# A pair-product tower over 39 embedding tables: a fifth streamed table for the last quad, and the last tile's first layer in two halves

## The diff under test

For quad 3 five tables are streamed and not four, so GpSimd makes 128 gathers and not 132. The new table's three VectorE strips and 20 ScalarE rows stand in step 3, its split and lookup in step 4. The last strip of the first table moves from before to behind the pair products of step 0. With five lookups in a step the places between the first layer's parts are 2, 3, 4, 6, 7. The last tile's first layer is cut into two halves of 256 outputs, each with its own ReLU, transposes, high and low parts and second-layer products.

```diff
--- before.py
+++ after.py
@@ -79,7 +79,7 @@
 ROWS_FROM = 4
 STREAM_ROWS = -(-12500 // STREAM_LOW)
 
-STREAMED = (0, 0, 3, 4)
+STREAMED = (0, 0, 3, 5)
 X = max(STREAMED)
 
 STRIPS = ((0, 26), (26, 46), (46, 72), (72, STREAM_ROWS))
@@ -149,14 +149,16 @@
 STEP_UNITS = {2: [(NQ + i, 2) for i in range(STREAMED[2])], 4: [(NQ + i, 3) for i in range(STREAMED[3])]}
 
 
-VECTOR_STRIPS = {0: ([(0, 0), (0, 2)], [(0, 3)], [(1, 0), (1, 2)]),
+VECTOR_STRIPS = {0: ([(0, 0), (0, 2)], [], [(0, 3), (1, 0), (1, 2)]),
                  1: ([(1, 3)], [], [(2, 0), (2, 2)]),
                  2: ([(2, 3)], [], [(3, 0), (3, 2)]),
-                 3: ([(3, 3)], [], [])}
+                 3: ([(3, 3)], [], [(4, 0), (4, 2), (4, 3)])}
 SCALAR_STRIPS = {0: [(0, 0, 20), (1, 0, 4)], 1: [(1, 4, 20), (2, 0, 8)], 2: [(2, 8, 20), (3, 0, 12)],
-                 3: [(3, 12, 20)]}
-
-SPLITS = {1: ([0], [], [1]), 2: ([], [2], []), 3: ([], [], [3])}
+                 3: [(3, 12, 20), (4, 0, 20)]}
+
+LOOK_AT = ((2, 4, 6, 7), (2, 3, 4, 6, 7))
+
+SPLITS = {1: ([0], [], [1]), 2: ([], [2], []), 3: ([], [], [3]), 4: ([], [4], [])}
 
 
 def build(nc, ids, ids_T, dense, tables, small_rows, stream_rows, coef, const, w1, w2, b2, w3, rows_of_2, out):
@@ -265,8 +267,10 @@
             return columns[:, :].rearrange("p (k t b) -> p k t b", k=2, t=TT)[:, :, t, :]
 
 
-        last_h1_ps = h1_ps
         last_h1T_ps = looked_ps[:, :].rearrange("p (k b) -> p k b", b=P)
+
+        PARTS = [(0, slice(0, M1)), (1, slice(0, M1 // 2)), (1, slice(M1 // 2, M1))]
+        last_h1_parts = [h1_ps[0][:, :], h1_ps[1][:, 0:N1 // 2], zt_ps[0][:, 0:N1 // 2]]
         last_h2_ps = [sel_ps[:, 0:N2], zt_ps[1][:, 0:N2]]
 
         def h1_slot(h1, t):
@@ -681,9 +685,11 @@
                                                in1=h1_hi[:, part].bitcast(f32),
                                                op0=ALU.max, op1=ALU.subtract).then_inc(h1_lo_made, 1)
 
-            def last_h1_low(t):
-                dve.wait_ge(last_hi_made, t + 1)
-                nc.vector.tensor_tensor(h1_slot(h1_lo, t), last_h1T_ps, h1_slot(h1_hi, t).bitcast(f32),
+            def last_h1_low(part):
+                dve.wait_ge(last_hi_made, part + 1)
+                t, chunks = PARTS[part]
+                nc.vector.tensor_tensor(h1_slot(h1_lo, t)[:, chunks, :], last_h1T_ps[:, chunks, :],
+                                        h1_slot(h1_hi, t)[:, chunks, :].bitcast(f32),
                                         ALU.subtract).then_inc(last_lo_made, 1)
 
             def last_y(t):
@@ -758,11 +764,11 @@
                         pairs(g + 1, nxt, 1, first, last)
                     zt_low_of(1)
                     rows_out(g, reduce=True)
-                    for t in range(TT):
-                        last_h1_low(t)
-                        if t > 0:
-                            last_y(t - 1)
-                    last_y(TT - 1)
+                    last_h1_low(0)
+                    last_h1_low(1)
+                    last_y(0)
+                    last_h1_low(2)
+                    last_y(1)
                     return
                 sum_strips(begin)
                 if (g + 1, 0) not in ROW_TURNS.values():
@@ -780,8 +786,9 @@
                 split_tables(split_pairs)
                 kept_of(2, 3)
                 pairs(g + 1, nxt, 1)
+                kept_of(3, 4)
                 h1_low(g, 1)
-                kept_of(3, 4)
+                kept_of(4, 5)
                 for c in range(3):
                     zt_low(g + 1, nxt, c)
                 sum_strips(end)
@@ -931,8 +938,8 @@
                 strips_of(1, 4)
                 hots(3, 4)
                 strips_of(2, 4)
+                hots(4, 5)
                 h1_high(g, 1)
-                hots(4, 5)
                 if late:
                     zt_high_of(0)
                 else:
@@ -953,13 +960,14 @@
                     place_looked(numbers[0][1], back_ps, min(lanes), column, len(lanes), 3 + with_units.index(g))
                 if late:
                     zt_high_of(1)
-                    for t in range(TT):
-                        act.wait_ge(last_h1_done, t + 1)
-                        nc.scalar.activation(h1_rows[:, t, :], last_h1_ps[t][:, :], ACT.Relu).then_inc(
+                    for part, (t, chunks) in enumerate(PARTS):
+                        columns = slice(chunks.start * P, chunks.stop * P)
+                        act.wait_ge(last_h1_done, part + 1)
+                        nc.scalar.activation(h1_rows[:, t, columns], last_h1_parts[part], ACT.Relu).then_inc(
                             last_h1_made, 1)
-                        act.wait_ge(last_h1T_done, t + 1)
-                        nc.scalar.activation(h1_slot(h1_hi, t), last_h1T_ps, ACT.Copy).then_inc(
-                            last_hi_made, 1)
+                        act.wait_ge(last_h1T_done, part + 1)
+                        nc.scalar.activation(h1_slot(h1_hi, t)[:, chunks, :], last_h1T_ps[:, chunks, :],
+                                             ACT.Copy).then_inc(last_hi_made, 1)
                 if g < ROWS_FROM:
                     act.wait_ge(y_done, g + 1)
                     nc.scalar.activation(y[:, g * TT:(g + 1) * TT], h2_ps[:, 0:TT], ACT.Copy).then_inc(y_made, 1)
@@ -1158,26 +1166,32 @@
                                                 stop=(k == n_chunks - 1 and (a, b) == terms[-1]))
                 return last
 
-            def last_first_layer(t, chunks):
+            def last_first_layer(part, chunks):
+                t, outputs = PARTS[part]
+                columns = slice(outputs.start * P, outputs.stop * P)
                 pe.wait_ge(zt_lo_made, 3 * (STEPS - 1) + 3 * t + chunks[-1] // 2 + 1)
-                last = by_rows(last_h1_ps[t][:, :], (zt_hi, zt_lo), (w1_hi, w1_lo), K1, chunks, t)
+                last = by_rows(last_h1_parts[part], (zt_hi, zt_lo),
+                               (w1_hi[:, :, columns], w1_lo[:, :, columns]), K1, chunks, t)
                 if chunks[-1] == K1 - 1:
                     last.then_inc(last_h1_done, 1)
 
-            def last_turn(t):
-
-                pe.wait_ge(last_h1_made, t + 1)
-                if t > 0:
-                    pe.wait_ge(last_lo_made, t)
-                for k in range(M1):
+            def last_turn(part):
+                t, chunks = PARTS[part]
+                pe.wait_ge(last_h1_made, part + 1)
+                if part:
+                    pe.wait_ge(last_lo_made, part)
+                for k in range(chunks.start, chunks.stop):
                     last = nc.tensor.transpose(last_h1T_ps[:, k, :], h1_rows[:, t, k * P:(k + 1) * P],
                                                ident[:, :])
                 last.then_inc(last_h1T_done, 1)
 
-            def last_second_layer(t):
-                pe.wait_ge(last_lo_made, t + 1)
-                by_rows(last_h2_ps[t], (h1_hi, h1_lo), (w2_hi, w2_lo), M1, range(M1), t).then_inc(
-                    last_h2_done, 1)
+            def last_second_layer(part):
+                t, chunks = PARTS[part]
+                pe.wait_ge(last_lo_made, part + 1)
+                last = by_rows(last_h2_ps[t], (h1_hi, h1_lo), (w2_hi, w2_lo), M1,
+                               range(chunks.start, chunks.stop), t)
+                if chunks.stop == M1:
+                    last.then_inc(last_h2_done, 1)
 
             def step(g):
 
@@ -1217,10 +1231,8 @@
                 pe.wait_ge(zt_lo_made, 3 * (g + 1))
                 for n in range(1, 2 * M1):
                     first_layer(n // 2, n % 2)
-                    if n in (2, 4, 6):
-                        look(n // 2 - 1)
-                    if n == 2 * M1 - 1:
-                        look(3)
+                    if n in LOOK_AT[found > QT]:
+                        look(LOOK_AT[found > QT].index(n))
                 if not late:
                     pe.wait_ge(z_made, TT * (g + 2))
                     pe.wait_ge(dense_copied, g + 2)
@@ -1251,9 +1263,13 @@
                     last_first_layer(1, range(0, 3))
                     last_turn(0)
                     last_first_layer(1, range(3, K1))
+                    last_first_layer(2, range(0, 3))
                     pe.wait_ge(rows_added, TT * (STEPS - 1 - ROWS_FROM))
                     last_second_layer(0)
                     last_turn(1)
+                    last_first_layer(2, range(3, K1))
+                    last_second_layer(1)
+                    last_turn(2)
                 if g < ROWS_FROM:
                     pe.wait_ge(h2_made, M2 * (g + 1))
                     for t in range(TT):
@@ -1262,7 +1278,7 @@
                                                     w3_sb[:, m:m + 1], start=(m == 0), stop=(m == M2 - 1))
                     last.then_inc(y_done, 1)
                 if late:
-                    last_second_layer(1)
+                    last_second_layer(2)
 
             def turn_features(c):
```

## The program it belongs to

```python
# ids: 2048 x 39; tables: 39 of 1000, 1250, 12500 or 125000 rows x 64
e = jnp.stack([tbl_0[ids[:, 0]], ..., tbl_38[ids[:, 38]]], axis=1)   # 2048 x 39 x 64
s = jnp.sum(e, axis=-1)                                              # 2048 x 39
z = s[:, _ROW] * s[:, _COL]                                          # all 741 pairs i < j
h = jnp.concatenate([z, dense_ctx], axis=1)                          # 2048 x 757
h = jnp.maximum(h @ W_top1 + b_top1, 0.0)                            # 757 x 512
h = jnp.maximum(h @ W_top2 + b_top2, 0.0)                            # 512 x 256
y = h @ W_top3                                                       # 256 x 1
```

## Baseline

| | before |
|---|---|
| time, median of 3 runs | 200.44 us (200.38 to 202.27) |
| the profiled execution: its time / its span | 200.2 us / 198.4 us |
| PE (TensorE matmul) busy | 175.7 us (89%) |
| DVE (VectorE) busy | 131.0 us (66%) |
| ACT (ScalarE) busy | 92.3 us (47%) |
| POOL (GpSimd) busy | 134.0 us (68%) |
| indirect gathers | 132, mean 1009 ns, about 0.3 us of issue between two |
| granted TensorE clock | full in all 40 slices |

### One profiled run, no edit

How to read it: one execution, slowest core, us unless ns; L and a number is a source line. 1 busy time by engine, 2 the same in 40 slices (tenths; PEclk the granted TensorE clock), 3 DMA queues, 4 the chain that set the end, 5 groups by cost and what they waited for, 6 DMA issues and landing times.

```text
span 198.4 us, 3398 instructions
## 1 busy us (share of the span) xinstructions
PE 175.7 (89%) x1223; PEld 138.7 (70%) x1223; DVE 131.0 (66%) x225; ACT 92.3 (47%) x309; POOL 134.0 (68%) x140
## 2 busy tenths in 40 slices
PE   0949799999999769699899689999999999999973
PEld 0723244453545339599899678999987998998862
DVE  2274557955699959969879868683387356356624
ACT  3554354544885355558748734643424314211330
POOL 3777777777778877877777877787788777750000
PEclk9999999999999999999999999999999999999999
DMA  5967999999968616987928811111111111110000
GB/s 162 322 214 231 359 325 374 387 353 335 281 177 316 201 25 191 361 342 248 406 80 281 304 21 26 30 22 26 30 26 20 30 20 26 30 26 0 0 3 2
DMA packets 12230, 32.81 MB, mean 165 GB/s; under 512 B 3310, under 2 KB 4694, under 8 KB 11062
## 3 DMA queue, kind: packets, MB, share of 16 engines
q1 hardware_dynamic: 7846, 28.20, 41.5%
q0 software_dynamic: 4224, 4.33, 9.7%
q10 hardware_dynamic: 144, 0.07, 0.1%
HBM read 32.51 MB, written 0.08 MB: 164 GB/s over the span
## 4 chain that ended last, share of the span: by engine, by line
POOL 61%; issue 19%; PE 15%; DMA 3%; DVE 2%; ACT 0%
POOL rows L502 61%; PE h_ps L1156 6%; PE h_ps L1117 4%; DMA ids_sb<-in_ids 1%; PE sel_ps L1156 1%; DMA rows<-in_tbl,ids_sb 1%; PE zt_ps L1156 1%; PE zt_ps L1093 1%; DVE z L657 0%; PE looked_ps L1173 0%; PE zt_ps L1107 0%; DVE h_lo L686 0%; ACT h_hi L961 0%; DVE s L628 0%; DVE kept L695 0%
## 5 line engine op out<-in xcount | busy, mean ns | idle before, releaser
L502 POOL DMA_INDIRECT rows<-in_tbl,ids_sb x132 | 133.2, 1009 | 42.3 <-issue 39.9
L1117 PE MATMUL h_ps<-zt_hi,w_hi 128*128 128x256 f32 x168 | 47.3, 282 | 1.3 <-DVE zt_lo L665 1.3
L1117 PE MATMUL h_ps<-zt_lo,w_hi 128*128 128x256 f32 x168 | 46.9, 279 | 0.0
L1117 PE MATMUL h_ps<-zt_hi,w_lo 128*128 128x256 f32 x168 | 46.8, 279 | 0.0
L1117 PEld LDWEIGHTS h_ps<-zt_hi,w_hi 128*128 128x128 f32 x168 | 31.6, 188 | 2.8 <-issue 2.4
L1117 PEld LDWEIGHTS h_ps<-zt_lo,w_hi 128*128 128x128 f32 x168 | 31.5, 188 | 0.4
L1117 PEld LDWEIGHTS h_ps<-zt_hi,w_lo 128*128 128x128 f32 x168 | 31.5, 188 | 0.0
L622 DVE SCALAR_TENSOR_TENSOR kept<-low_spread,const_sb,h_ps 96x512 f32<-96x512 uint8 (+1 forms) x24 | 17.6, 741 | 7.3 <-PE h_ps L1018 7.2
L593 DVE TENSOR_REDUCE strip_sums<-piece 128x26 f32<-128x1664 f32 x12 | 22.0, 1876 | 0.0
L835 ACT ACTIVATE onehot<-a_ps 128x512 fp32r<-128x512 f32 x25 | 14.9, 595 | 15.0 <-PE a_ps L1009 14.4
L879 ACT ACTIVATE piece<-piece 128x64 f32<-128x64 f32 x80 | 19.2, 247 | 0.2 <-DMA piece<-in_stream 0.2
(11 more groups left out here) (133 smaller groups left out, 316.4 us busy)
## 6 DMA issues: line engine op xcount, KB each, us to landing
piece<-in_stream SPq DMA_DIRECT2D x12, 832.0 KB, 7.1
piece<-in_small SPq DMA_DIRECT2D x9, 1024.0 KB, 15.1
piece<-in_stream SPq DMA_DIRECT2D x4, 640.0 KB, 7.3
rows<-in_tbl,ids_sb POOLq DMA_INDIRECT x132, 2.8
piece<-in_w SPq DMA_DIRECT2D x2, 768.0 KB, 19.2
low_spread<-low_dram SPq DMA_DIRECT2D x6, 192.0 KB, 8.8
low_spread<-low_dram SPq DMA_DIRECT2D x3, 256.0 KB, 17.4
piece<-in_w SPq DMA_DIRECT2D x1, 512.0 KB, 14.8
```

What stands on the lines that cost most here:

```text
L502: nc.gpsimd.indirect_dma_start(out=rows[:, slot, t, f * D:(f + 1) * D], out_offset=None, in_=tables[f], in_offset=bass.IndirectOffsetOnAxi ...
L1117: last = nc.tensor.matmul(out_ap, lhs[a][:, k, m * P:(m + 1) * P], rhs[b][:, k * NB:(k + 1) * NB], start=(k == 0 and (a, b) == terms[0]), ...
```

## Expected

TensorE was taken to bound the kernel from 120 us. From 200.44 us, plus 0.9 work and 1.0 stalls, less 0.3 gathers and 0.6 tail, it summed to 201.4 us; predicted 201.3 us, range 199.4 to 202.9.

## Timing with the edit

The edit cost 3.5% of the run time.

The changed kernel took 207.78 us (median of 4 runs, 206.10 to 208.91); the kernel before, on the same chips, 201.36 us (median of 4, 200.38 to 204.12). The ratio is 1.035, with a 95% interval of 1.029 to 1.041: slower by 3.5%, some 7 us. Every ratio in this document leaves out runs that took over 1.5% longer than the fastest run of the same kernel (here the one of 204.12 us), while the medians are of all runs.

The account below looks back on a forecast made before the run.

Parts of the forecast that it names:

- the price of the fifth table: In TensorE's step 4: 0.9 us of added work plus 1.0 us of stalls.
- The gathers that were saved: Quad 3, GpSimd: four fewer gathers of about 1.25 us shorten a chain TensorE hardly waits for; 0.3 us back.
- The moved strip: First table's last strip, step 0: leaves VectorE's sum unchanged, so it was given nothing.
- The fifth lookup: TensorE, step 4: one one-hot product, two for the selection and a collection, four passes of about 0.23 us, 0.9 us.
- the collection: TensorE, step 4: one of the fifth table's four passes, about 0.23 us.
- The closer looks: Step 4, behind first-layer parts 2, 3, 4, 6, 7: TensorE stalls about 0.7 us at the third, 0.3 us at the second.
- The three new strips: VectorE, about 5.4 us: fit into its waits behind step 3, the longest 2.8 us, and leave it barely late.
- The halved tail: Last tile: part of the second layer runs under ScalarE and VectorE; net 0.6 us back.

## Review

### Why the prediction was wrong

The forecast was 201.3 us with a range up to 202.9 us; measured were 207.78 us, 3.5% above the kernel before. The step that failed is the price of the fifth table: the forecast put it at 1.9 us (0.9 us of work and 1.0 us of stalls, both in TensorE's step 4), and it cost 4.3 us over steps 3, 4 and 5. This is the main cause. With the strip of the first table put back in its old place and the fifth table kept, the kernel still took 203.84 us, 2.1% above before (1.1 to 3.1%), and its steps 3, 4 and 5 took 51.72 us where the kernel with only the preparations for a fifth table took 47.45 us. What the forecast left out is a wait for ScalarE's strip of the new table in step 3 (1.2 to 1.4 us) and most of the product that collects its result (0.84 us and not 0.23). The gathers that were saved had held TensorE up by only 0.3 us.

The rest of the loss is less firmly explained. The moved strip, forecast at nothing, brought one wait of 2.4 us of TensorE. By itself that came out nearly even (steps 0 to 2: 47.15 us for 46.97), but in three traces TensorE's clock fell to half behind it, at a price of 1.7 us. That the move brought the fall is suggested by these traces and not shown.

1. *TensorE bounds the kernel from 120 us, and four gathers fewer give back only 0.3 us.* Right in size. GpSimd worked 5.7 us less and nothing of that size came back. Step 5, where the kernel before waited for a gather, takes 15.20 us there and 14.85 and 14.87 us in two other four-table kernels (the preparations alone, the moved strip alone), which did not wait there: 0.3 us. But TensorE did not bound the kernel before alone. The chain of work that ended last ran through GpSimd's gathers up to 162.7 us, where VectorE waited 0.38 us for one; its shares on the page, and that wait:

```profile
POOL 61%; issue 19%; PE 15%; DMA 3%; DVE 2%; ACT 0%
```

```profile
162.77 0.55 DVE L628 TENSOR_REDUCE s<-rows 128x6 f32<-128x384 f32 x1 [0.38 <-DMA rows<-in_tbl,ids_sb]
```

TensorE stood idle for 0.34 us behind that wait, so fewer gathers could give back no more there, while work added to TensorE counted nearly in full.

2. *The fifth lookup costs TensorE four passes, 0.9 us.* Undersized, the term being the collection. The product for the one-hot and the two selections were about 0.7 us, as forecast. The collection is two instructions for each lookup and did not take 0.23 us: four lookups are collected in 0.99 us in the kernel with only the preparations, five in 1.83 us in the changed one, by the chains of both:

```profile
154.30 0.99 PE looked_ps L1050 x8
```

```profile
161.60 1.83 PE looked_ps L1057 x10
```

The fifth added 0.84 us. In the code the first four write to four different groups of 32 partitions, and the fifth adds to the group of the first; six instructions for three tables took about as long as eight, so those overlap. The Trainium skill ("TensorE: Matmul & The Clock Gate", section "Part 3: Packing small matmuls — row/col tiling") says that products addressed to different parts of the array can run at the same time; the trace agrees, by eight instructions of 0.6 us each in 0.99 us. That the fifth runs behind them for want of a free group was read from code and trace, not tried.

3. *The closer looks stall TensorE for 0.7 us at the third and 0.3 us at the second.* Right, by TensorE's timeline of the changed kernel:

```profile
150.39 0.68 PE L1026 MATMUL sel_ps<-onehot,stream_table 128*98 128x512 f32 x2 [0.43 <-DVE kept L626]
...
153.00 0.68 PE L1026 MATMUL sel_ps<-onehot,stream_table 128*98 128x512 f32 x2 [0.63 <-DVE kept L626]
```

The waits are 0.43 us at the second and 0.63 us at the third, 1.06 in all. Step 4 grew by 2.3 us against the kernel with only the preparations: 0.7 us of products and 1.06 us of waits leave about 0.5 us that is not accounted for. Step 5, which has the longer collection in it, grew by 0.65 us.

4. *The three new strips fit into VectorE's waits behind step 3 and leave it barely late.* True of VectorE, but the forecast had no term for ScalarE's strip of the same table. Its load was issued behind one that had to wait for VectorE to free a buffer, ScalarE waited 1.4 us for it in step 3, and the step grew by 1.2 to 1.4 us. With that load issued first, step 3 went back to 15.61 us, the old value (15.66 to 15.72 us with four tables). With the first table's strip put back, step 3 took 16.98 us, and there a gather landed late as well (6.53 us after its issue), for which TensorE waited 1.15 us; the strip loads that ran beside it may have held it up.

5. *The moved strip leaves VectorE's sum unchanged, so it gives nothing.* The sum was unchanged; that it gives nothing does not follow, because the order changed who waits when. The pair products of step 0 came earlier, and step 0 shrank by 1.6 us (14.70 to 13.14 us between the marks); but the strip then stood before step 1's pair products, and TensorE, now early, waited 2.4 us for them in place of 0.56 us. Without a fall of the clock that comes out even within half a microsecond. In three of the four traces of kernels with five tables and the moved strip TensorE's clock fell to half for 3.4 us right after that wait, and steps 0 to 2 took 48.8 us for 47.0. No trace with the strip in its old place has a fall there (the kernel before, the preparations alone, the strip put back). But the three falls are all from one chip, where only one trace has the strip in its old place, and the strip put back was run on another chip; there the move alone, in the kernel before, had the wait and kept the full clock, and it was no slower beyond the measurement (ratio 1.003, 0.998 to 1.008). So the chip is a rival that these runs do not exclude.

6. *The halved tail gives 0.6 us back.* Right in kind: from the first low part of the last tiles the end came 0.4 us earlier in every kernel with the halves. The stretch before it also became 0.4 us shorter in all of them, and the runs do not part the halves from the fifth table there.

In sum, against the kernel with only the preparations: 1.9 for the moved strip with the fall, 1.2 for step 3, 2.2 for step 4, 0.65 for step 5, less 0.8 at the end, is 5.2 us. That kernel took 200.96 us, and two kernels with all of the change and an edit that turned out to matter little (the load of the high ids in 80 rows, filler products) took 206.87 and 207.71 us on the same chip, 5.9 and 6.8 us more. The remaining 1 to 2 us is open. For the kernel with the strip put back the same sum nearly closes: 4.3 us for steps 3 to 5, less 0.8 at the end, is 3.5 us, and it took 203.84 us for 200.56 of the kernel before on its chip. Between it and the changed kernel's 207.78 us lie 3.9 us, of which the moved strip explains 0.2 us, or 1.9 with the fall.

The changed kernel's own profiled run has 5.85 us of its excess before the first step, where a small table's sum began 3.1 us later and TensorE ran at half clock for 6.8 us. Late starts of this kind also meet kernels without the fifth table: the move alone started 4.7 us later than the kernel before, and the preparations alone made no difference to the median (200.96 us for 201.0). But that run, at 208.91 us, is only 1.1 us above the median of its four, so one unlucky launch does not explain the median. Whether the full change makes late starts more frequent is not shown.

### What to carry to other kernels

Before work is moved off an engine that the bottleneck hardly waits for, price what it becomes on the bottleneck, and follow every engine that gets a part of it: here the loads' order on one queue held up a strip that no sum of busy times shows. An order change that leaves an engine's total alone can still pile small waits of TensorE into one long one; look at the granted clock behind the longest wait in several traces, since one trace may miss the fall. Compare step by step between marks that repeat (here to 0.2 us) before trusting the difference of two spans, for a single launch can hide or feign several us at its start.

### What was not expected of the hardware

- A wait of TensorE of 2.4 us was followed by half the clock for 3.4 us in three traces, all of one chip and of the changed kernel with a small edit (one load cut into 80 rows, filler products added, one strip loaded earlier), and by the full clock in two (the changed kernel as it is, and, on another chip, the kernel before with the moved strip alone). Each fall cost 1.7 us (48.8 us for 47.15 over steps 0 to 2).
- The early loads of nearly the same front land at very different times: the first low part of the steps came at 70.3 to 76.1 us over eight traces of eight kernels, and at 70.25 and 74.94 us in two whose front is the same. Kernels whose later steps wait for gathers take up part of that; the kernel with only the preparations started 2.2 us later and ended 1.0 us later than the one before.
- A fall of the clock while TensorE waits for loads anyway, at 11 to 19 us, is in the trace of the kernel with only the preparations, whose ten runs lie between 200.1 and 202.3 us with mean clocks from 0.983 to 1.00.
